# Sums of the landmark softmax and of the segment sums taken by VectorE instead of ScalarE's accumulators

## The chip, the cores and the metric

The kernel runs on the 8 cores of one Trainium2 chip. Each core works on all 32 images, with no exchange between cores, and writes 4 of them. The metric is device time in microseconds (us) of the slowest core. The engines are TensorE (PE, its weight loads PEld), VectorE (DVE), ScalarE (ACT), GpSimd (POOL) and SyncE (SP). Each runs its own queue in order, and waits on semaphores that the others raise.

## The reference, cut to what matters

```python
x = x + _L0_conv_ref(_gn(x), ...)      # dynamic 3x3 convolution on group-normalised x
x = x + _L1_conv_ref(_gn(x), ...)      # Nystrom attention on the group-normalised result

# inside _L1_conv_ref, per image and head (8 heads of 16 channels, n = 48*48 = 2304 tokens, m = 64 landmarks)
q_land = q.reshape(b, h, m, l, d).mean(axis=3)      # means over segments of l = 36 tokens
k_land = k.reshape(b, h, m, l, d).mean(axis=3)
attn2 = softmax(einsum('bhid,bhjd->bhij', q_land, k_land), axis=-1)     # 64 x 64 per head
attn2_inv = moore_penrose_pinv(attn2)   # its start divides by a maximum over ALL images and heads
out = softmax(sim1) @ attn2_inv @ (softmax(sim3) @ v) + depthwise residual
```

The start value of the pseudo-inverse needs a maximum over the landmark softmaxes of all 32 images. So every core computes the convolution and the landmark softmax of all 32 images, and the rest for its own 4.

## The kernel before, in words

The kernel has three stages: `phase_conv` (to about 375 us of the trace), `phase_pinv` and `phase_attention`. The change lies in `phase_conv` alone. There five hand-written instruction streams, one for each engine, go through rounds `t = -3 .. 31`. A round is a software pipeline over images: it loads and measures image `t+3`, prepares the dynamic weights of `t+2`, convolves `t+1`, adds the residual of `t`, takes the segment sums of `t-1`, normalises the statistics of `t-2` and does the landmark softmax of `t-3`. Nothing but the text of each engine's function `one(t)` sets the order; the last round, `t = 31`, is written apart in `last_rounds()`, where the projections of attention are interleaved.

What one steady round does, in the order of each queue (lines are those of the profile):

- ACT: `image_mean` (L625, mean of image t+2 by an accumulator), `x1_mean_` (L637, the total of the 64 segment sums of image t-2 by an accumulator), three `f_out` (L647), `x1_square` (L632), `softmax_exp` (L673, four exponentials of 64 columns, each with an accumulator that is read into `SM`), `y_out` (L655), `image_square` (L620), `y_out`, `dynamic_weights` (L660, output `Wd`), `landmarks_out` (L665, output `qk`). In the trace each accumulator shows as an ACTIVATION_READ_ACCUMULATOR of its own.
- DVE: two `residual` (L399); in rounds t = 7, 11, .., 27 a `column_max` (L479) between them; `statistics` (L405 to L412, then L420 and L422); one `maxima` (L431); `scale` (L438 `wcs`, L443 `xl`); `score_max` (L469); two `residual`; `landmark_sums` (L459, output `lsum`); `tap_factors` (L449 to L454); `softmax_factor` (L474, the reciprocal of `SM`); two `maxima`.
- POOL: `spread_keys` (L297, `kbd`, which waits for `qk`), `x1_half_1` (L277), `rstd` (L288, which `scale` waits for), `x1_half_2` (L283, which waits for `xl`), `image_half` (L270), `normalise` (L303, which waits for the reciprocal of L474).
- PE: `group_stats` (L842) waits for the two means of ACT, `x_mean` and `x1_mean`; before it stand two `f_chunk` (L814), behind it the third. `tap_weights` (L857) waits for the table of L454 and feeds L660. In the last round the projections of attention stand between these (L906, L908).

`v.drain()` on DVE makes the next instruction wait until the one in front has written its result. The means in `st` are combined over groups of channels by `group_stats`, and `statistics` turns them into variance and mean.

Of the kernel before, what the change touches and what calls it, by code (L numbers as in the profile page):

```python
# [137 lines left out]
def phase_conv(nc, g):  # L138
# [8 lines left out]
    with ExitStack() as ph:  # L147
# [16 lines left out]
        gm2, g2, v2, r2, mhalf = (t_(n, [C, 2]) for n in ("gm2", "g2", "v2", "r2", "mhalf"))  # L164
# [92 lines left out]
        def _(pool):  # L257
# [56 lines left out]
            p.memset(mhalf[:], -0.5)  # L314
            p.memset(st[:], 0.0)
# [76 lines left out]
        def _(dve):  # L392
# [9 lines left out]
            def statistics(t):  # L402

                dve.wait_ge(st_ps, turn(t))
                v.tensor_copy(gm2[:], pS[:, 0:2])  # L405
                v.tensor_scalar(gseg[:], pS[:, 1:2], float(SEG), None, ALU.mult)
                if here(t + 2):
                    v.tensor_scalar(nfb[:], pS[:, 0:1], -1.0, None, ALU.mult)
                v.drain()
                v.scalar_tensor_tensor(g2[:], pS[:, 0:2], 1.0, gm2[:], ALU.mult, ALU.mult)  # L410
                v.drain()
                v.scalar_tensor_tensor(v2[:], pS[:, 2:4], EPS, g2[:], ALU.add, ALU.subtract).then_inc(st_var, 1)  # L412
                if here(t + 2):
                    centre(t + 2)
# [18 lines left out]
            def scale(t):  # L433

                n, l = t + 2, t - 2
                dve.wait_ge(st_rstd, turn(t))
                if here(n):
                    v.tensor_scalar(wcs[:, n % 2, :], wc4[:, 0:CM], r2[:, 0:1], None, ALU.mult).then_inc(n_xs, 1)  # L438
                if here(l):
                    if l >= FIRST:  # L440
                        v.tensor_copy(R2[:, l - FIRST:l - FIRST + 1], r2[:, 1:2]).then_inc(d_factors, 1)
                        v.tensor_scalar(NM2[:, l - FIRST:l - FIRST + 1], gm2[:, 1:2], -1.0, r2[:, 1:2], ALU.mult, ALU.mult).then_inc(d_factors, 1)
                    v.tensor_scalar(xl[:], lsum[:, l % 2, :], gseg[:], r2[:, 1:2], ALU.subtract, ALU.mult).then_inc(l_xl, 1)  # L443
# [11 lines left out]

            def landmark_sums(b):

                dve.wait_ge(x1_half, b + 1)
                v.tensor_reduce(lsum[:, b % 2, :], sum2[:], axis=AX.X, op=ALU.add).then_inc(x1_sums, 1)  # L459

            def last_sums(b):

                v.drain()
                v.tensor_reduce(lsum[:, b % 2, :], X1[:, b % MINE, :].rearrange("p (m s) -> p m s", s=SEG), axis=AX.X, op=ALU.add).then_inc(x1_sums, 1)

# [40 lines left out]
            def statistics_pair():  # L506
# [3 lines left out]
                v.tensor_copy(gm2[:], means)  # L510
                v.tensor_scalar(gsegp[:], means, float(SEG), None, ALU.mult)
# [5 lines left out]
            def scale_pair():  # L517
# [7 lines left out]
                v.scalar_tensor_tensor(NM2[:, first:first + 2], gm2[:], -1.0, r2[:], ALU.mult, ALU.mult)  # L525
# [85 lines left out]
        def _(act):  # L611
# [22 lines left out]
            def x1_mean_(b):  # L634

                act.wait_ge(x1_sums, b + 1)
                a.activation(junkl[:, b % 2], lsum[:, b % 2, :], ACT.Copy, scale=1.0 / N, accum_out=st[:, b % 2, 1:2]).then_inc(x1_mean, 1)  # L637

# [28 lines left out]
            def softmax_exp(y):  # L667
# [4 lines left out]
                for p in range(PAIRS):  # L672
                    last = a.activation(ex[:, p, :], pL[:, 256 + LM * p:256 + LM * (p + 1)], ACT.Exp, bias=nmx[:, p:p + 1],  # L673
                                        accum_out=SM[:, y, p:p + 1])
# [46 lines left out]
            def last_rounds():  # L721
# [3 lines left out]
                x1_mean_(t - 2)  # L725
# [7 lines left out]
                x1_mean_(t)  # L733
                x1_mean_(t - 1)
# [21 lines left out]
            def one(t):  # L756
# [7 lines left out]
                if here(t - 2):  # L764
                    x1_mean_(t - 2)
# [1250 lines left out]
```

## Time and profile before

| | |
|---|---|
| runs shown | 729.48 us median of 3 (728.62 to 746.54) |
| the profiled execution | 729.89 us; span of its slowest core 728.1 us, 1.8 us around it |
| spans of the 8 cores | 723.9 to 728.1 us |
| busy over the span | PE 88%, DVE 74%, ACT 73%, POOL 49%, PEld 49% |
| steady rounds of the convolution | about 60 to 320 us of the span |

The span is shared by stages with different limits. In the slices of the page from about 55 to 310 us ACT is at 9 tenths or more in every slice, PE, DVE and POOL at 8 or 9; behind them the load of DVE, ACT and POOL falls. The granted TensorE clock in those slices is full (9 of 10 tenths or more, 1.00 in the windows). A timeline row gives start, duration, engine, line, operation and, in brackets, how long the engine stood idle before it and what released it. Rows of one engine may overlap: an instruction may start before the one in front has ended, so the cost of an instruction to its queue is the distance from its start to the next start.

### The profile page before, as it was taken

The numbers are of one execution on the slowest core, as the hardware profiler recorded it, in microseconds if no ns is written. First come the engines' busy times: TensorE is split into PE (matmuls) and PEld (weight loads), VectorE is DVE, ScalarE is ACT, GpSimd is POOL, SyncE is SP. The second block draws the span as 40 slices with busy tenths as digits, with TensorE's granted clock in tenths as the row PEclk, the third lists the DMA queues.
The fourth block names the chain that finished last, engine by engine and source line by source line (L and its number), as shares of the span: only waits on it lengthen the run. The fifth ranks groups of instructions, "written<-read, shape, count | busy, mean of one in ns | idle before, by whom it ended". The sixth has DMA issues, their size and how long they took to land. (4 is left out here: it accounts for less than half of the span.)

```text
span 728.1 us, 18297 instructions; the slowest of 8 cores (723.9 to 728.1 us)
## 1 busy us (share of the span) xinstructions
PE 637.4 (88%) x7050; PEld 359.7 (49%) x7050; DVE 539.1 (74%) x1143; ACT 528.8 (73%) x1184; POOL 359.1 (49%) x336
## 2 busy tenths in 40 slices
PE   0899898999999999996989997999899989998974
PEld 0444444444444444444468886544554455445521
DVE  2598888888888888867748997587458745874476
ACT  3589999999999999987647996665575557564630
POOL 2388988888988888875504530122012301221000
PEclk9999999999999999998889999999999999999998
DMA  8433333263333323100000000000100010001001
GB/s 249 146 133 131 132 131 112 86 189 132 132 131 131 105 101 124 67 1 1 1 1 1 1 1 2 3 1 1 67 3 1 1 67 3 1 1 66 5 0 66
DMA packets 7942, 45.96 MB, mean 63 GB/s; under 512 B 688, under 2 KB 2736, under 8 KB 3376
## 3 DMA queue, kind: packets, MB, share of 16 engines
q1 hardware_dynamic: 7856, 44.79, 17.8%
q8 instruction: 57, 0.93, 0.5%
q14 instruction: 29, 0.24, 0.1%
HBM read 40.07 MB, written 4.72 MB: 62 GB/s over the span
## 5 line engine op out<-in xcount | busy, mean ns | idle before, releaser
L827 PE MATMUL PS<-c_FP,c_Wd 128*64 128x288 f32 x768 | 108.3, 417 | 0.7 <-ACT c_FP L647 0.7
L399 DVE SCALAR_TENSOR_TENSOR X<-PS,c_bias_o,XV 128x576 f32<-128x576 f32 x128 | 98.3, 803 | 2.0 <-PE PS L796 2.0
L270 POOL TENSOR_TENSOR c_hx<-XV 128x1152 f32<-128x1152 f32 x32 | 86.5, 2702 | 2.4 <-DVE c_wcs L438 2.1
L431 DVE TENSOR_REDUCE c_raw<-XV 128x3 f32<-128x768 f32 x96 | 87.0, 930 | 0.0
L1498 DVE TENSOR_REDUCE M<-PS 128x8 bf16<-128x512 f32 x72 | 46.4, 686 | 51.1 <-PE PS L1742 51.1
L814 PE MATMUL PS<-XV,c_wcs 128*32 128x384 f32 (+1 forms) x768 | 78.3, 498 | 1.0 <-ACT c_FP L647 0.2
L1533 DVE RECIPROCAL rec<-PS 128x384 f32<-128x384 f32 x24 | 61.4, 2558 | 22.8 <-PE PS L1815 22.8
L277 POOL TENSOR_TENSOR c_sum<-X 128x1152 f32<-128x1152 f32 x31 | 71.0, 2289 | 4.9 <-issue 4.6
L620 ACT ACTIVATE junk<-XV 128x2304 bf16<-128x2304 f32 x32 | 68.9, 2152 | 3.4 <-DMA XV<-in_x 2.1
L1609 ACT ACTIVATE E<-PS 128x768 f32<-128x768 f32 x48 | 38.9, 823 | 43.1 <-PE PS L1787 43.1
L827 PEld LDWEIGHTS PS<-c_FP,c_Wd 128*64 128x64 f32 x768 | 52.1, 137 | 35.4 <-ACT c_FP L647 3.4
L647 ACT ACTIVATE c_FP<-PS,c_fb 128x384 f32<-128x384 f32 x96 | 53.7, 607 | 17.4 <-PE PS L814 17.4
L632 ACT ACTIVATE junk<-X 128x2304 bf16<-128x2304 f32 x31 | 65.5, 2113 | 0.0
L796 PE MATMUL PS<-c_Y,c_T 32*128 32x288 f32 x512 | 55.5, 447 | 1.3 <-DVE X L399 1.3
L283 POOL TENSOR_TENSOR c_sum<-c_sum 128x576 f32<-128x576 f32 x31 | 40.6, 1311 | 25.5 <-DVE c_xl L443 24.8
L1601 ACT ACTIVATE E<-PS 128x1024 f32<-128x1024 f32 x36 | 36.9, 1024 | 14.9 <-PE PS L1721 14.9
L1333 POOL COPY VH<-XV 32x408 f32<-32x408 f32 (+1 forms) x24 | 11.9, 494 | 64.2 <-ACT XV L1631 63.1
L1114 POOL TENSOR_SCALAR V<-Q 128x512 f32<-128x512 f32 x24 | 20.1, 837 | 43.6 <-DVE Q L1175 22.7
L1453 POOL TENSOR_TENSOR X<-X,Z 128x384 f32<-128x384 f32 x18 | 18.0, 998 | 46.0 <-ACT Z L1652 46.0
L625 ACT ACTIVATE c_junkm<-c_hx 128x1152 bf16<-128x1152 f32 x32 | 38.8, 1213 | 0.7 <-POOL c_hx L270 0.7
L673 ACT ACTIVATE c_ex<-PS,c_nmx 128x64 f32<-128x64 f32 x120 | 35.8, 313 | 4.8 <-DVE c_nmx L469 4.6
L796 PEld LDWEIGHTS PS<-c_Y,c_T 32*128 32x128 f32 x512 | 26.4, 183 | 20.6 <-issue 20.6
(227 smaller groups left out, 1501.8 us busy)
## 6 DMA issues: line engine op xcount, KB each, us to landing
XV<-in_x SPq DMA_DIRECT2D x32, 1152.0 KB, 5.2
out<-X SPq DMA_DIRECT2D x3, 1152.0 KB, 4.3
out<-X SPq DMA_DIRECT2D x1, 768.0 KB, 3.2
c_T<-in_tables SPq DMA_DIRECT2D x1, 609.5 KB, 10.8
TM<-in_skew SPq DMA_DIRECT2D x1, 512.0 KB, 8.0
TNP<-in_skew SPq DMA_DIRECT2D x1, 384.0 KB, 10.2
out<-X SPq DMA_DIRECT2D x1, 384.0 KB, 2.3
K<-in_consts SPq DMA_DIRECT2D x1, 377.0 KB, 8.9
```

The costliest lines, as they stand in the source:

```text
L270: p.tensor_tensor(hx[:], X[:, u % XRING, 0:N // 2], X[:, u % XRING, N // 2:N], ALU.add).then_inc(x_half, 1)
L277: p.tensor_tensor(sum1[:], seg[:, :, 0:SEG // 2], seg[:, :, SEG // 2:SEG], ALU.add)
L399: v.scalar_tensor_tensor(out_rows(X1[:, b % MINE, :], half, par), PS[:, O_BANK + par:O_BANK + par + 3:2, 0:YCOLS].rearrange("p h (i w) -> ...
L431: v.tensor_reduce(raw2[:, n % 2, KK * k:KK * (k + 1)], part, axis=AX.XY, op=ALU.max)
L620: a.activation(junk[:, int(u == 1)], src, ACT.Square, scale=N ** -0.5, accum_out=st[:, u % 2, 2:3])
L632: a.activation(sink, src, ACT.Square, scale=N ** -0.5, accum_out=st[:, b % 2, 3:4]).then_inc(x1_squared, 1)
L647: a.activation(FP[:, per * c:per * (c + 1), 1:WW + 1], PS[:, f_bank(c), F_COLS[c]].rearrange("p (i w) -> p i w", w=WW), ACT.Relu, bias=fb[ ...
L796: last = mm(PS[:, O_BANK + q, 0:YCOLS], wfz[rows, q, :], Y[rows, b % 2, YCOLS * half:YCOLS * (half + 1)], start=True, stop=True)
L814: last = mm(dst[:, WW * (first - per * c):WW * (last_ - per * c)], wcs[:, m % 2, :], rows[:, r0:r0 + 2 * (last_ - first) - 1:2, :], start= ...
L827: last = mm(PS[64 * h:64 * (h + 1), Y_BANK + half, Y_COLS], Wd[:, m % 2, 64 * dx:64 * (dx + 1)], FP[:, i0:i0 + 2 * per - 1:2, dx:dx + WW], ...
L1498: v.tensor_reduce(bass.AP(groups.tensor, groups.offset, [list(groups.ap[0]), [ROWS, PAIRS], [1, 2]]), PS[:, AUX[bank], :].rearrange("p (g ...
L1533: v.reciprocal(rec[:], PS[:, DEN_BANK, 0:CW])
```

## The change

Five accumulators of ACT go, in each round: the four exponentials lose `accum_out`, and `x1_mean_` is removed with its function. DVE gets two reductions: `softmax_factor` sums the four rows of 64 exponentials into `SM` and drains ahead of the reciprocal, and a new `total` drains and sums the 64 segment sums into `st`. Because `total` leaves a sum where there was a mean, the factor 1/N goes into the operations that follow: `gm2` is multiplied by a small tile `per_n` (set by two memsets at the start), and three immediates change. `statistics_pair` and `scale_pair` of the last round change in the same way; the two softmaxes of the last pair of images keep their accumulators.

```diff
+            p.memset(per_n[:, 0:1], 1.0)
+            p.memset(per_n[:, 1:2], float(N) ** -2)
...
             def statistics(t):
-                v.tensor_copy(gm2[:], pS[:, 0:2])
-                v.tensor_scalar(gseg[:], pS[:, 1:2], float(SEG), None, ALU.mult)
+                v.tensor_tensor(gm2[:], pS[:, 0:2], per_n[:], ALU.mult)
+                v.tensor_scalar(gseg[:], pS[:, 1:2], float(SEG) / N, None, ALU.mult)
...
+            def total(b, slot):
+
+                v.drain()
+                v.tensor_reduce(st[:, b % 2, 1:2], lsum[:, slot, :], axis=AX.X, op=ALU.add).then_inc(x1_mean, 1)
+
             def landmark_sums(b):
 
                 dve.wait_ge(x1_half, b + 1)
                 v.tensor_reduce(lsum[:, b % 2, :], sum2[:], axis=AX.X, op=ALU.add).then_inc(x1_sums, 1)
+                total(b, b % 2)
 
             def last_sums(b):
...
+                total(b, b % 2)
...
             def softmax_factor(y):
 
                 dve.wait_ge(l_exp, y + 1)
+                v.tensor_reduce(SM[:, y, :], ex[:], axis=AX.X, op=ALU.add)
+                v.drain()
                 v.reciprocal(RC[:, y, :], SM[:, y, :]).then_inc(l_rc, 1)
...
-            def x1_mean_(b):
-
-                act.wait_ge(x1_sums, b + 1)
-                a.activation(junkl[:, b % 2], lsum[:, b % 2, :], ACT.Copy, scale=1.0 / N, accum_out=st[:, b % 2, 1:2]).then_inc(x1_mean, 1)
...
-                    last = a.activation(ex[:, p, :], pL[:, 256 + LM * p:256 + LM * (p + 1)], ACT.Exp, bias=nmx[:, p:p + 1],
-                                        accum_out=SM[:, y, p:p + 1])
+                    last = a.activation(ex[:, p, :], pL[:, 256 + LM * p:256 + LM * (p + 1)], ACT.Exp, bias=nmx[:, p:p + 1])
...
                 norm(0)
-                x1_mean_(t - 2)
                 norm(1)
...
                 softmax_exp(t - 3)
-                x1_mean_(t)
-                x1_mean_(t - 1)
                 landmarks_out(t - 2)
...
-                if here(t - 2):
-                    x1_mean_(t - 2)
```

The queue of DVE in a steady round of the program before, from `scale` to the first of the two late `maxima` (L438 `scale`, L459 `landmark_sums`, L449 to L454 `tap_factors`, L474 `softmax_factor`):

```order
L438 TENSOR_SCALAR c_wcs<-c_T,c_r 128x32
L443 TENSOR_SCALAR c_xl<-c_lsum,c_gseg,c_r 128x64
L469 TENSOR_REDUCE c_nmx<-PS 128x4
L399 SCALAR_TENSOR_TENSOR X<-PS,c_bias_o,XV 128x12x48 x2
L459 TENSOR_REDUCE c_lsum<-c_sum 128x64
L449 TENSOR_TENSOR c_fb<-PS,c_T 128x1
L450 TENSOR_TENSOR PS<-PS,c_T 18x128
L452 SCALAR_TENSOR_TENSOR PS<-PS,c_T 18x128
L454 TENSOR_TENSOR c_T<-PS,c_T 18x128
L474 RECIPROCAL RC<-SM 128x4
```

The same place of DVE's queue in the changed program (lines have moved: L440 is `scale`, L466 `landmark_sums`, L461 `total`, L483 and L485 `softmax_factor`):

```order
L440 TENSOR_SCALAR c_wcs<-c_T,c_r 128x32
L445 TENSOR_SCALAR c_xl<-c_lsum,c_gseg,c_r 128x64
L478 TENSOR_REDUCE c_nmx<-PS 128x4
L401 SCALAR_TENSOR_TENSOR X<-PS,c_bias_o,XV 128x12x48 x2
L466 TENSOR_REDUCE c_lsum<-c_sum 128x64
L461 TENSOR_REDUCE c_st<-c_lsum 128x1
L451 TENSOR_TENSOR c_fb<-PS,c_T 128x1
L452 TENSOR_TENSOR PS<-PS,c_T 18x128
L454 SCALAR_TENSOR_TENSOR PS<-PS,c_T 18x128
L456 TENSOR_TENSOR c_T<-PS,c_T 18x128
L483 TENSOR_REDUCE SM<-c_ex 128x4
L485 RECIPROCAL RC<-SM 128x4
```

Two reductions have come in, L461 ahead of the tap factors and L483 ahead of the reciprocal; nothing else has changed places.

The queue of ACT in the same round before, from the exponentials to the next round's `f_out`:

```order
L673 ACTIVATE c_ex,SM<-PS,c_nmx 128x64 x4
L655 COPY c_Y<-PS 128x288
L620 ACTIVATE junk,c_st<-XV 128x2304
L655 COPY c_Y<-PS 128x288
L660 ACTIVATE c_Wd<-PS 128x192
L665 COPY c_qk<-PS 128x128
L625 ACTIVATE c_junkm,c_st<-c_hx 128x1152
L637 ACTIVATE c_junkl,c_st<-c_lsum 128x64
L647 ACTIVATE c_FP<-PS,c_fb 128x8x48 x3
```

And in the changed program:

```order
L679 ACTIVATE c_ex<-PS,c_nmx 128x64 x4
L661 COPY c_Y<-PS 128x288
L631 ACTIVATE junk,c_st<-XV 128x2304
L661 COPY c_Y<-PS 128x288
L666 ACTIVATE c_Wd<-PS 128x192
L671 COPY c_qk<-PS 128x128
L636 ACTIVATE c_junkm,c_st<-c_hx 128x1152
L653 ACTIVATE c_FP<-PS,c_fb 128x8x48 x3
```

The second output `SM` of the exponentials is gone, and with L637 the step between `image_mean` and `f_out`; the order of the rest is the same.

## Rows read from the trace of the kernel before

**Rows 1.** Windows view, 20 us: busy time (instructions) of PE, PEld, DVE, ACT, POOL; clock, DMA
```profile
200.00:220.00 20.00, 18.73 (x210) 9.60 (x208) 17.44 (x47) 19.00 (x47) 17.44 (x13) 1.00 0.34 120
```

**Rows 2.** Timeline of one steady round, POOL: start, us, engine, line, operation, [idle, releaser]
```profile
157.21 1.04 POOL L297 TENSOR_TENSOR c_kbd<-c_qk,c_pmask 128x512 f32<-128x512 f32 x1 [0.26 <-ACT c_qk L665]
...
224.79 0.62 POOL L303 TENSOR_TENSOR XALL<-c_ex,RC 128x256 f32<-128x256 f32 x1
225.67 1.04 POOL L297 TENSOR_TENSOR c_kbd<-c_qk,c_pmask 128x512 f32<-128x512 f32 x1 [0.26 <-ACT c_qk L665]
...
230.66 1.31 POOL L283 TENSOR_TENSOR c_sum<-c_sum 128x576 f32<-128x576 f32 x1 [0.84 <-DVE c_xl L443]
```

**Rows 3.** Timeline of ACT and PE in a steady round
```profile
230.92 0.30 ACT L673 ACTIVATE c_ex<-PS,c_nmx 128x64 f32<-128x64 f32 x1
231.12 0.20 ACT L673 ACTIVATION_READ_ACCUMULATOR c_ex<-PS,c_nmx 128x1 f32 x1
231.21 0.31 ACT L673 ACTIVATE c_ex<-PS,c_nmx 128x64 f32<-128x64 f32 x1
...
234.75 0.37 ACT L660 ACTIVATE c_Wd<-PS 128x192 f32<-128x192 f32 x1
...
236.27 0.30 ACT L637 ACTIVATE c_junkl<-c_lsum 128x64 f32<-128x64 f32 x1
236.51 1.10 ACT L647 ACTIVATE c_FP<-PS,c_fb 128x384 f32<-128x384 f32 x2
...
236.92 0.24 PE L842 MATMUL PS<-c_st,K 128*32 128x4 f32 x8 [0.63 <-ACT c_junkl L637]
...
238.11 0.58 ACT L647 ACTIVATE c_FP<-PS,c_fb 128x384 f32<-128x384 f32 x1 [0.50 <-PE PS L814]
```

**Rows 4.** Timeline of DVE in a steady round
```profile
229.85 0.24 DVE L438 TENSOR_SCALAR c_wcs<-c_T,c_r 128x32 f32<-128x32 f32 x1 [0.60 <-POOL c_r L288]
...
232.01 0.74 DVE L459 TENSOR_REDUCE c_lsum<-c_sum 128x64 f32<-128x576 f32 x1
232.67 0.15 DVE L449 TENSOR_TENSOR c_fb<-PS,c_T 128x1 f32<-128x1 f32 x1
...
233.09 0.29 DVE L452 SCALAR_TENSOR_TENSOR PS<-PS,c_T 18x128 f32<-18x128 f32 x1
233.45 0.28 DVE L454 TENSOR_TENSOR c_T<-PS,c_T 18x128 f32<-18x128 f32 x1
233.66 0.15 DVE L474 RECIPROCAL RC<-SM 128x4 f32<-128x4 f32 x1
...
237.22 0.16 DVE L405 COPY c_gm<-PS 128x2 f32<-128x2 f32 x1 [0.26 <-PE PS L842]
```

**Rows 5.** Groups by line of DVE: reductions, out<-in xcount | busy us, mean ns
```profile
L469 DVE TENSOR_REDUCE c_nmx<-PS 128x4 f32<-128x256 f32 x30 | 12.5, 417 | 0.0
L1129 DVE TENSOR_REDUCE cm<-cs 128x1 f32<-128x128 f32 x1 | 0.3, 286 | 0.1
L479 DVE TENSOR_REDUCE RM<-PS 128x1 f32<-128x256 f32 x8 | 3.2, 406 | 1.7 <-PE PS L889 1.7
```

**Rows 6.** Timeline of round t = 29, where DVE, POOL and ACT wait on each other
```profile
321.75 0.15 DVE L474 RECIPROCAL RC<-SM 128x4 f32<-128x4 f32 x1
...
322.09 0.61 POOL L303 TENSOR_TENSOR XALL<-c_ex,RC 128x256 f32<-128x256 f32 x1 [2.04 <-DVE RC L474]
...
322.50 0.33 ACT L660 ACTIVATE c_Wd<-PS 128x192 f32<-128x192 f32 x1 [0.97 <-PE PS L857]
```

**Rows 7.** Timeline of the last two rounds, t = 30 and 31
```profile
329.65 0.41 PE L866 MATMUL PS<-c_xl,W 128*128 128x64 f32 x2 [0.16 <-ACT c_ex L673]
...
336.80 1.30 POOL L283 TENSOR_TENSOR c_sum<-c_sum 128x576 f32<-128x576 f32 x1 [0.16 <-issue]
...
337.30 1.14 DVE L443 TENSOR_SCALAR c_xl<-c_lsum,c_gseg,c_r 128x64 f32<-128x64 f32 x1
...
342.60 1.65 PE L906 MATMUL PS<-W,XV 128*128 128x128 f32 x6 [1.16 <-DVE XV L485]
```

More of the change, by code:

```diff
@@ L163, in phase_conv @@
         st = t_("st", [C, 2, 4])
-        gm2, g2, v2, r2, mhalf = (t_(n, [C, 2]) for n in ("gm2", "g2", "v2", "r2", "mhalf"))
+        gm2, g2, v2, r2, mhalf, per_n = (t_(n, [C, 2]) for n in ("gm2", "g2", "v2", "r2", "mhalf", "per_n"))
         gseg = t_("gseg", [C, 1])
@@ L441, in scale @@
                         v.tensor_copy(R2[:, l - FIRST:l - FIRST + 1], r2[:, 1:2]).then_inc(d_factors, 1)
-                        v.tensor_scalar(NM2[:, l - FIRST:l - FIRST + 1], gm2[:, 1:2], -1.0, r2[:, 1:2], ALU.mult, ALU.mult).then_inc(d_factors, 1)
+                        v.tensor_scalar(NM2[:, l - FIRST:l - FIRST + 1], gm2[:, 1:2], -float(N), r2[:, 1:2], ALU.mult, ALU.mult).then_inc(d_factors, 1)
                     v.tensor_scalar(xl[:], lsum[:, l % 2, :], gseg[:], r2[:, 1:2], ALU.subtract, ALU.mult).then_inc(l_xl, 1)
@@ L509, in statistics_pair @@
                 means, squares = (pS[:, 0:8].rearrange("p (i k) -> p i k", k=4)[:, :, k] for k in (1, 3))
-                v.tensor_copy(gm2[:], means)
-                v.tensor_scalar(gsegp[:], means, float(SEG), None, ALU.mult)
+                v.tensor_scalar(gm2[:], means, float(N) ** -2, None, ALU.mult)
+                v.tensor_scalar(gsegp[:], means, float(SEG) / N, None, ALU.mult)
                 v.drain()
@@ L524, in scale_pair @@
                 v.tensor_copy(R2[:, first:first + 2], r2[:])
-                v.scalar_tensor_tensor(NM2[:, first:first + 2], gm2[:], -1.0, r2[:], ALU.mult, ALU.mult)
+                v.scalar_tensor_tensor(NM2[:, first:first + 2], gm2[:], -float(N), r2[:], ALU.mult, ALU.mult)
             def score_max_pair(i):
```

## The prediction

> **What bounds the kernel now.** I read the windows view first, to see which engine is full where the change lies. In a 20 us window of the steady rounds ACT is busy 19.00 us, PE 18.73, DVE 17.44 and POOL 17.44 [rows 1]. ACT leads, but no engine is far behind, so what ACT gives up is worth only as much as the next loop allows. The timeline then shows how the loops hang together. `spread_keys` on POOL starts at 157.21 and, seven rounds later, at 225.67 [rows 2], so a round takes 9.78 us. The loop that sets this is ACT's: `group_stats` on PE stands idle 0.63 us for `x1_mean_` of ACT, and ACT then stands idle 0.50 us for the third `f_chunk` behind `group_stats` [rows 3]. So ACT waits on PE for what PE waited for from ACT.
>
> The other engines have little slack against these 9.78 us. POOL waits 0.26 us for ACT's `qk`; its longer wait of 0.84 us, for `xl` of DVE, is no slack, since `xl` stands behind POOL's own `rstd` [rows 2]. So the loop POOL, DVE, POOL needs 9.78 - 0.26 = 9.52 us. DVE waits 0.60 us for `rstd` and 0.26 us for `group_stats` [rows 4], so its own queue needs 9.78 - 0.86 = 8.92 us. One number more is needed, the cover behind the reciprocal. I measure from `wcs`, at which `scale` starts, since POOL, PE and DVE all hang on it once a round. The reciprocal starts 233.66 - 229.85 = 3.81 us after `wcs` [rows 4]. `normalise` on POOL starts at 224.79 with no idle time in front, 5.06 us ahead of the next `wcs`, so 9.78 - 5.06 = 4.72 us after its own [rows 2, 4]. Where POOL did wait for the reciprocal, it started 322.09 - 321.75 = 0.34 us after the reciprocal's start [rows 6]. The reciprocal may therefore come 4.72 - 3.81 - 0.34 = 0.57 us later before POOL stops for it.
>
> **What ACT is relieved of.** An exponential and its accumulator read take 231.21 - 230.92 = 0.29 us from start to start, 0.09 of it the read (231.12 to 231.21); `x1_mean_` takes 236.51 - 236.27 = 0.24 us [rows 3]. Without the four reads and `x1_mean_` ACT's loop is 0.24 + 4 x 0.09 = 0.60 us shorter. If a bare exponential needs only the 0.15 us that are left of those 0.24 when the read's 0.09 goes, it is 0.24 + 4 x 0.14 = 0.80 us. ACT's loop then needs 8.98 to 9.18 us and no longer sets the round.
>
> **What DVE gets.** Instructions on DVE overlap by about 0.07 us where nothing lies between: L454 lasts 0.28 us and the reciprocal starts 0.21 us after it. Where a drain stands between, the next start comes 0.07 us behind the end: L452 lasts 0.29 us, L454 starts 0.36 us after it [rows 4]. A reduction of 256 elements takes 417 ns, one of 128 takes 286 ns [rows 5], so about 1.02 ns an element, and one of 64 about 286 - 65 = 221 ns. Both reductions are in these sizes, though the 256 of the row come from PSUM and here from SBUF.
>
> - `total`: L459 now holds the queue 0.66 us (232.01 to 232.67) for 0.74 us of work [rows 4]. With the drain it holds it 0.74 + 0.08 = 0.82, which is 0.16 more, and the reduction holds it 0.22 - 0.07 = 0.15. Together 0.31 us.
> - `softmax_factor`: 0.42 us for the reduction and 0.08 for its drain, 0.50 us.
> - `gm2` by `per_n` in place of a copy, and the changed immediates: two elements, nothing. The two memsets lie ahead of the first image's arrival. That `x1_mean` comes a round earlier from DVE costs nothing; PE asks for it later.
>
> Sum: 0.81 us a round on DVE. From below, without any cost of the drains, it is 0.15 + 0.35 = 0.50 us. From above, with no overlap at all and a drain on both sides of each reduction, it is 0.46 + 0.58 = 1.04 us. I take 0.81, since drains in the same queue show their 0.07 on each occasion.
>
> A rule speaks for less. The Trainium skill, page "VectorE: DVE Perf Modes", section "The DRAIN you can't avoid", says that every DVE instruction is followed by a flush before the next starts, so that an explicit drain would add nothing; the additions would then be the bare 0.22 + 0.42 = 0.64 us, an estimate from that rule and the same rows, and the time would be about 727 us. The starts in the rows contradict it here: L449 starts 0.08 us ahead of the end of L459.
>
> **The sum.** With 0.81 us more in front of it, the reciprocal comes 0.81 - 0.57 = 0.24 us too late for POOL. `normalise` stands ahead of `spread_keys`, `x1_half_1` and `rstd` in POOL's queue, and `scale` on DVE waits for `rstd`, so the whole loop is stretched by 0.24 us. On the other side the wait of 0.26 us for `qk` goes, if `qk` comes earlier: the loop is 9.78 - 0.26 + 0.24 = **9.76 us**. `qk` stands behind `Wd` on ACT, and `Wd` stands behind the tap table of DVE, which comes 0.31 us later; in round 29 `Wd` starts 322.50 - 321.75 = 0.75 us after the instruction behind the table [rows 6], so here at 3.81 + 0.31 + 0.75 = 4.87 us after `wcs`, against 234.75 - 229.85 = 4.90 now [rows 3, 4]. That is just early enough: `normalise` then ends later than `qk` arrives. DVE's own queue needs 8.92 + 0.81 = 9.73 us, almost the same, and its waits are all but gone. With a `column_max` (406 ns [rows 5], 0.33 from start to start) it needs 10.06 us; now these rounds take 9.78 as well, since DVE's waits absorb them.
>
> The rounds with both reductions and with `maxima` are t = 3 to 28, 26 of them, 6 with a `column_max`: 20 x (9.76 - 9.78) + 6 x (10.06 - 9.78) = +1.3 us. Then the end. In round 29 `Wd` already waits for the tap table, 0.97 us [rows 6]: +0.31. In round 30 PE waits for the exponentials [rows 7]: -0.36. In round 31 PE waits 1.16 us for a copy of DVE that has two `total`s in front of it [rows 7]: +0.62. Together +0.6 us. The stages behind do the same as before. The sum is 729.89 + 1.3 + 0.6 = 731.8 us for the profiled execution, whose time is its span of 728.1 and 1.8 around it; the median shown is 0.4 below it, so **731.3 us**.
>
> **The rivals.**
>
> - *ACT's relief comes through.* ACT has the highest busy time and its loop is the one that closes [rows 1, 3]. If VectorE's additions vanished in its waits, 26 rounds x 0.60 to 0.80 us would give 709 to 714 us. Against it: POOL's loop alone needs 9.52 us [rows 2], so rounds of 9.18 aren't to be had by this change. The Trainium skill, "Perfetto Trace Analysis", section "Identifying the Most-Contended Engine", says to take the engine with the highest occupancy as the bottleneck and to relieve it first; by that rule this rival is the forecast. Chance 0.05.
> - *The additions are cheap.* At 0.50 us they stay under the cover of 0.57. POOL's loop of 9.52 us sets the round, DVE's with `column_max` is 9.75: 20 x (-0.26) + 6 x (-0.03) = -5.4 us, about 725 us. For it speaks only that the sizes are read from other reductions. Chance 0.20.
> - *The additions are dear.* At 1.04 us the reciprocal is 0.47 late: 9.99 us, with `column_max` 10.29: 20 x 0.21 + 6 x 0.51 = +7.3, with the end 738 us. Chance 0.17.
> - *A stall between DVE and POOL (slower).* L443 took 1.14 us, for 64 elements, where it met `x1_half_2` on POOL: it started at 337.30 and POOL ran from 336.80 to 338.10 [rows 7], so 0.80 us passed until POOL was done. The new reductions run beside `image_half`. If one of them were held up so in each round, the cost is 26 x 0.80 = 20.8 us: 752 us. It decides from 14.6 / 26 = 0.56 us a round on. Against it: the reduction L459 stands in the same place, beside POOL's work, and takes 0.74 us for 576 elements [rows 4], what its size asks for at 1.02 ns an element and 0.15 us at the start. The Trainium skill, "SBUF — State Buffer", in its list on reading the diagram of ports, says that a DVE instruction in a two-port mode or with two SBUF inputs and one of GpSimd lock each other out for the whole instruction; the 1.14 us agree, and a reduction has one input. Chance 0.06.
>
> **How the numbers follow.** The forecast as worked out has 0.52, the others as given. The predicted time is that of the forecast, 731.3 us. The range runs from the cheap to the dear case, 725 to 738 us, whose prices are bounds, and leaves out the two far rivals (0.11 together) and some 0.07 for what the end of the stage may do beyond the terms above. Within 2% (14.6 us, about what a measurement of this kernel can tell from no change) lie the forecast and the two near rivals: 0.89. Faster by over 2%: 0.05, the first rival. Slower by over 2%: 0.06, the stall.
>
> **What the changed profile would show.** ACT's busy time in a 20 us window falls by about 2 us or more, and ACT now waits, for `nmx` ahead of the exponentials and for PE ahead of `Wd`. `group_stats` no longer names L637. The idle time of `scale` for `rstd` shrinks from 0.60 towards nothing, that of `spread_keys` for `qk` from 0.26 to nothing, and `normalise` waits for the reciprocal, which it does not now. L461 takes about 0.22 us and L483 about 0.42. Rounds are 9.76 us, with a step of 0.3 us in every fourth. Wrong would be: rounds at 9.5 us or below (the additions fitted under the cover), `normalise` without a wait, or a new reduction that takes over 0.6 us (the stall).

## The result, and the profile after

The changed kernel takes 735.46 us (median of 20 runs, 732.12 to 766.85) against 729.41 us of the kernel before (20 runs on the same chip). The ratio is 1.0068, with a 95% interval of 1.0052 to 1.0084: 0.7% slower. The execution of 766.85 us had one die at a granted clock of 0.86 to 0.88, and the ratios here and below leave out executions of that kind. The median lies inside the predicted range of 725 to 738 us, 4.2 us above the predicted 731.3. The profiled execution took 736.5 us, with a span of 734.7.

The windows view of the slowest core, in the same 20 us as [rows 1] (columns as there):

```profile
200.00:220.00 20.00, 18.38 (x212) 9.72 (x212) 18.85 (x53) 17.90 (x35) 17.49 (x13) 1.00 0.34 120
```

ACT fell from 19.00 to 17.90 us, DVE rose from 17.44 to 18.85, POOL stands where it was. The engine with the highest share was relieved, and the kernel is not faster. The timeline of POOL in two steady rounds, the place of [rows 2]:

```profile
227.26 0.62 POOL L303 TENSOR_TENSOR XALL<-c_ex,RC 128x256 f32<-128x256 f32 x1 [0.25 <-DVE RC L485]
227.85 1.04 POOL L297 TENSOR_TENSOR c_kbd<-c_qk,c_pmask 128x512 f32<-128x512 f32 x1
...
232.84 1.31 POOL L283 TENSOR_TENSOR c_sum<-c_sum 128x576 f32<-128x576 f32 x1 [0.84 <-DVE c_xl L445]
...
236.99 0.61 POOL L303 TENSOR_TENSOR XALL<-c_ex,RC 128x256 f32<-128x256 f32 x1 [0.25 <-DVE RC L485]
```

`spread_keys` (L297) has lost its wait of 0.26 us for `qk`, and `normalise` (L303) has got one of 0.25 us for the reciprocal. One wait has taken the place of another in the same queue. The round is 236.99 - 227.26 = 9.73 us, against 9.78 before. The timeline of DVE, the place of [rows 4]:

```profile
232.04 0.24 DVE L440 TENSOR_SCALAR c_wcs<-c_T,c_r 128x32 f32<-128x32 f32 x1
...
234.20 0.74 DVE L466 TENSOR_REDUCE c_lsum<-c_sum 128x64 f32<-128x576 f32 x1
235.03 0.22 DVE L461 TENSOR_REDUCE c_st<-c_lsum 128x1 f32<-128x64 f32 x1
235.17 0.15 DVE L451 TENSOR_TENSOR c_fb<-PS,c_T 128x1 f32<-128x1 f32 x1
...
236.16 0.40 DVE L483 TENSOR_REDUCE SM<-c_ex 128x4 f32<-128x256 f32 x1
236.63 0.18 DVE L485 RECIPROCAL RC<-SM 128x4 f32<-128x4 f32 x1
...
241.76 0.24 DVE L440 TENSOR_SCALAR c_wcs<-c_T,c_r 128x32 f32<-128x32 f32 x1
```

`wcs` no longer waits for `rstd`. From `wcs` to the reciprocal are now 236.63 - 232.04 = 4.59 us, 0.78 more than the 3.81 of before. The parts: `total` holds the queue from L466 to L451 for 0.97 us, against 0.66 for L459 alone [rows 4], so 0.31 more; L483 with its drain takes 236.63 - 236.16 = 0.47. The whole loop closes on these rows: 4.59 to the reciprocal, 236.99 - 236.63 = 0.36 on to `normalise`, 241.76 - 236.99 = 4.77 from there to the next `wcs`, 9.72 in all. ACT, the place of [rows 3]:

```profile
232.87 0.93 ACT L679 ACTIVATE c_ex<-PS,c_nmx 128x64 f32<-128x64 f32 x4
233.67 0.42 ACT L661 COPY c_Y<-PS 128x288 f32<-128x288 f32 x1
...
236.91 0.33 ACT L666 ACTIVATE c_Wd<-PS 128x192 f32<-128x192 f32 x1 [0.42 <-PE PS L857]
237.14 0.26 ACT L671 COPY c_qk<-PS 128x128 f32<-128x128 f32 x1
```

The four exponentials hold the queue for 233.67 - 232.87 = 0.80 us, 0.20 each instead of 0.29, so a read cost the 0.09 us that was reckoned. Of the 0.60 us a round that ACT saves, 0.42 now go into a wait ahead of `Wd`. The prediction had also looked for 2 us or more less on ACT in the window, where 1.1 came, and for a wait of the exponentials for `nmx`, which these rows do not have.

So the steady rounds are a little shorter, and the time is lost elsewhere. The next table gives the distances between the starts of `scale` (the row of `wcs`; round t runs from the `scale` of t to that of t + 1) as medians over the eight cores of the profiled executions, in us, with the median span of a core. It has all kernels of the experiments below, too.

| kernel | rounds 3 to 10 | rounds 11 to 28 | rounds 29, 30 | last round, `scale` to `scale` of the pair | from there to the end | span |
|---|---|---|---|---|---|---|
| before | 80.38 | 176.00 | 19.19 | 14.00 | 376.59 | 725.5 |
| after | 82.19 | 176.44 | 19.65 | 15.06 | 376.13 | 729.0 |
| relief only | 80.38 | 170.96 | 18.99 | 14.27 | 375.48 | 720.25 |
| softmax sums alone | 80.70 | 172.33 | 18.99 | 14.16 | 377.08 | 722.9 |
| total alone | 80.00 | 176.23 | 19.49 | 14.63 | 376.73 | 726.7 |
| late total | 79.83 | 171.45 | 18.98 | 14.16 | 375.66 | 718.6 |
| extra ahead | 84.76 | 182.10 | 19.94 | 15.06 | 377.33 | 738.7 |
| extra behind | 82.18 | 179.62 | 19.30 | 15.07 | 378.05 | 734.15 |
| memsets early | 78.26 | 176.43 | 19.65 | 15.06 | 378.72 | 727.75 |
| last round on ACT | 82.17 | 176.43 | 19.65 | 14.45 | 377.03 | 729.65 |
| late total, memsets early | 76.25 | 171.43 | 18.98 | 14.16 | 375.66 | 716.1 |
| before, memsets early | 78.26 | 176.12 | 19.19 | 14.00 | 375.21 | 722.75 |
| before, tiles shifted | 79.88 | 176.00 | 19.18 | 14.00 | 376.44 | 723.65 |

After against before: +1.81, +0.44, +0.46 and +1.06, together 3.77 us in the convolution rounds. Nearly half of it lies in rounds 3 to 10, which the prediction took for rounds like the others. They are not, though they lie from 60 to 140 us of the span, in what was counted above as steady rounds. The timeline of POOL there, before:

```profile
116.17 0.60 POOL L303 TENSOR_TENSOR XALL<-c_ex,RC 128x256 f32<-128x256 f32 x1
116.72 0.77 POOL L387 MEMSET VH<- 128x816 f32 x1
117.46 1.03 POOL L297 TENSOR_TENSOR c_kbd<-c_qk,c_pmask 128x512 f32<-128x512 f32 x1
...
126.34 0.65 POOL L303 TENSOR_TENSOR XALL<-c_ex,RC 128x256 f32<-128x256 f32 x1
```

and after:

```profile
117.77 0.61 POOL L303 TENSOR_TENSOR XALL<-c_ex,RC 128x256 f32<-128x256 f32 x1 [0.26 <-DVE RC L485]
118.32 0.78 POOL L389 MEMSET VH<- 128x816 f32 x1
119.06 1.04 POOL L297 TENSOR_TENSOR c_kbd<-c_qk,c_pmask 128x512 f32<-128x512 f32 x1
...
128.20 0.61 POOL L303 TENSOR_TENSOR XALL<-c_ex,RC 128x256 f32<-128x256 f32 x1 [0.26 <-DVE RC L485]
```

In each of the rounds 0 to 10 POOL clears a tile for a later stage (L387, L389 after), between `normalise` and `spread_keys`. Before, that work stood where POOL otherwise waits for `qk`: no wait of L297 shows, and the round was already 126.34 - 116.17 = 10.17 us. So there was no wait left that an earlier `qk` could give back, and the late reciprocal comes on top: 128.20 - 117.77 = 10.43 us.

The +0.44 of rounds 11 to 28 looks odd beside steady rounds that got shorter. It comes from three rounds: 12, 24 and 25 of the changed kernel take 0.12, 0.28 and 0.36 us longer than the rounds beside them, 0.76 in all. In round 25 DVE stands idle and no wait explains it:

```profile
284.45 0.22 DVE L461 TENSOR_REDUCE c_st<-c_lsum 128x1 f32<-128x64 f32 x1 [0.44 <-issue]
```

A pause of 0.20 us stands in round 12 ahead of L424, and in round 24 `normalise` starts 0.65 us behind the reciprocal's start instead of 0.36. The two pauses of DVE stand at the same instruction on all eight cores.

### The profile page after: what moved, and what is told of

The parts are those of the page before. It is cut to its first block and busy times, and to the rows that moved or that the text cites. A ratio compares the mean times of both kernels' runs of the same rounds, so it can differ in the third digit from the quotient of the medians.

```text
span 734.7 us, 18239 instructions; the slowest of 8 cores (727.3 to 734.7 us)
## 1 busy us (share of the span) xinstructions
PE 635.6 (87%) x7050; PEld 361.4 (49%) x7050; DVE 556.5 (76%) x1205; ACT 514.9 (70%) x1000; POOL 357.8 (49%) x338
## 5 line engine op out<-in xcount | busy, mean ns | idle before, releaser
L1498 DVE TENSOR_REDUCE M<-PS 128x8 bf16<-128x512 f32 x72 | 46.4, 686 | 53.3 <-PE PS L1742 53.3
L270 POOL TENSOR_TENSOR c_hx<-XV 128x1152 f32<-128x1152 f32 x32 | 84.1, 2630 | 2.3 <-DVE c_wcs L440 2.0
L814 PEld LDWEIGHTS PS<-XV,c_wcs 128*32 128x32 f32 x768 | 23.4, 111 | 27.0 <-issue 17.1
```

Source lines behind the costliest of these rows:

```text
L270: p.tensor_tensor(hx[:], X[:, u % XRING, 0:N // 2], X[:, u % XRING, N // 2:N], ALU.add).then_inc(x_half, 1)
L814: last = mm(dst[:, WW * (first - per * c):WW * (last_ - per * c)], wcs[:, m % 2, :], rows[:, r0:r0 + 2 * (last_ - first) - 1:2, :], start= ...
L1498: v.tensor_reduce(bass.AP(groups.tensor, groups.offset, [list(groups.ap[0]), [ROWS, PAIRS], [1, 2]]), PS[:, AUX[bank], :].rearrange("p (g ...
```

## The experiments

The theory: a round of the steady state is set by the loop POOL, DVE, POOL, in which DVE's additions count from the point at which they use up the cover of 0.57 us behind the reciprocal; what ACT saves is worth the 0.26 us wait of `spread_keys` for `qk`, and nothing where a memset fills that wait. The rivals are that ACT's relief counts in full, that DVE's time counts wherever it stands, and that the losses have some other cause.

**Relief only.** The five accumulators go and nothing comes to DVE. From the kernel before; the sums of the landmark softmax (replaced by a constant) and the second mean of the group norm are left out.

```diff
+            p.memset(SM[:], 32.0)
...
-                                        accum_out=SM[:, y, p:p + 1])
...
-                x1_mean_(t - 2)
...
-                    pe.wait_ge(x1_mean, l + 1)
+                    pe.wait_ge(x1_sums, l + 1)
```

> The kernel before with ScalarE's five accumulators taken out and nothing put on VectorE: the four exponentials have no accumulator, x1_mean_ is gone, PE waits for the segment sums instead, and SM holds a constant. So the softmax is not normalised by its own sums and the second group normalisation's mean is left at zero; the time is that of ScalarE's relief alone. Loop theory (POOL and VectorE together need 9.52 us a round, whatever ScalarE does): rounds without a memset on POOL fall from 9.78 to 9.52 us, rounds with one stay at 9.96 and 10.20 us, some 17 x 0.26 = 4.4 us less, about 725 us. Rival (ScalarE's loop sets the round, so its relief of 0.60 to 0.80 us comes through): 709 to 714 us.

Measured: 725.12 us, ratio 0.9908 (0.9874 to 0.9943). The starts of `wcs` on DVE in its timeline:

```profile
225.40 0.24 DVE L439 TENSOR_SCALAR c_wcs<-c_T,c_r 128x32 f32<-128x32 f32 x1 [0.65 <-POOL c_r L288]
...
234.89 0.24 DVE L439 TENSOR_SCALAR c_wcs<-c_T,c_r 128x32 f32<-128x32 f32 x1 [0.65 <-POOL c_r L288]
```

Rounds are 9.49 us, DVE still waits 0.65 for `rstd`, and rounds 3 to 10 have not moved (80.38 in both). Even with no cost at all on the other side, 0.60 us less of ACT's loop are worth 0.29 us a round, and nothing where the memsets stand. The rival of 709 to 714 us is out, and with it, for this kernel, the rule of the Trainium skill ("Perfetto Trace Analysis", section "Identifying the Most-Contended Engine") by which the engine of the highest occupancy is the bottleneck: ACT was that engine, at 19.00 of 20 us, and the others stood too close behind.

**Softmax sums alone, total alone.** Each half of the change for itself. The first adds to the kernel before only this (and takes `accum_out` from the exponentials, as the change does):

```diff
             def softmax_factor(y):
                 dve.wait_ge(l_exp, y + 1)
+                v.tensor_reduce(SM[:, y, :], ex[:], axis=AX.X, op=ALU.add)
+                v.drain()
```

> Only the softmax half of the change: VectorE sums the exponentials, x1_mean_ stays on ScalarE. Loop theory: the reciprocal comes 0.50 us later, which is under the cover of 0.57, so POOL does not wait for it and memset rounds stay at 9.96 and 10.20 us; rounds without one fall to about 9.55 us; 17 x 0.23 = 4 us less, about 726 us, and the last round costs nothing. Rival (each reduction on VectorE costs what it lasts, cover or not): 26 x 0.4 more than the relief gives, above 735 us.

The second is the changed kernel with these two instructions out again and the accumulators of the exponentials back.

> Only the segment half of the change: total on VectorE, x1_mean_ gone from ScalarE, the accumulators of the exponentials kept. Loop theory: 0.31 us on VectorE is under the cover, but the tap table comes 0.31 us later, and with it Wd and qk on ScalarE, so rounds stay near 9.75 us and memset rounds at 9.96 and 10.20; the last rounds cost 0.5 to 1 us as in the whole change; 729 to 731 us. Rival (the losses of the whole change come from total): 733 us or more.

Measured: 728.91 us, ratio 0.9972 (0.9948 to 0.9995), and 729.99 us, 0.9982 (0.9959 to 1.0004). In the timeline of the softmax sums alone:

```profile
227.82 0.24 DVE L438 TENSOR_SCALAR c_wcs<-c_T,c_r 128x32 f32<-128x32 f32 x1 [0.17 <-POOL c_r L288]
231.63 0.40 DVE L474 TENSOR_REDUCE SM<-c_ex 128x4 f32<-128x256 f32 x1
232.10 0.18 DVE L476 RECIPROCAL RC<-SM 128x4 f32<-128x4 f32 x1
...
237.31 0.24 DVE L438 TENSOR_SCALAR c_wcs<-c_T,c_r 128x32 f32<-128x32 f32 x1 [0.17 <-POOL c_r L288]
```

The reciprocal stands 4.28 us after `wcs`, 0.47 later than before, and the round is 9.49 us, as short as with nothing on DVE: 0.47 is under the cover of 0.57. The time was expected at 726 and came out 3 us higher (the kernel before took 730.38 on this chip). The rounds are about as expected (176.00 - 172.33 = 3.7 us less in rounds 11 to 28), and the rest lies outside them: 377.08 behind the last round, and more cores with a dip of the clock (26 of 64 core spans; told below). In the total alone `spread_keys` still waits for `qk`, which again comes late since the accumulators of the exponentials are back:

```profile
225.06 1.04 POOL L297 TENSOR_TENSOR c_kbd<-c_qk,c_pmask 128x512 f32<-128x512 f32 x1 [0.27 <-ACT c_qk L669]
...
234.79 1.04 POOL L297 TENSOR_TENSOR c_kbd<-c_qk,c_pmask 128x512 f32<-128x512 f32 x1 [0.27 <-ACT c_qk L669]
```

Its 0.31 us are under the cover as well. Neither half delays `normalise`; both together (0.78) do.

**Late total.** The changed kernel with `total` behind `softmax_factor` instead of ahead of the tap factors, without its drain, since other instructions now lie between.

```diff
             def total(b, slot):
-                v.drain()
                 v.tensor_reduce(st[:, b % 2, 1:2], lsum[:, slot, :], axis=AX.X, op=ALU.add).then_inc(x1_mean, 1)
...
             def landmark_sums(b):
...
-                total(b, b % 2)
...
                     softmax_factor(t - 3)
+                if here(t - 1):
+                    total(t - 1, (t - 1) % 2)
```

> The whole change with total moved behind the reciprocal, without its drain (tap_factors drains in between); in the last round both totals stand behind the reciprocal too. Loop theory: the reciprocal comes 0.50 us later in place of 0.81, under the cover, so normalise on POOL does not wait; memset rounds go back from 10.18 and 10.43 to 9.96 and 10.20 us, other rounds to VectorE's own 9.57 us (9.73 now); about 4 us less than the whole change, 730 to 732 us. Rival (only the length of VectorE's queue counts): 0.16 us of drain in the rounds without a memset and nothing in the rounds with one, 733 us.

Measured: 722.96 us, ratio 0.9889 (0.9845 to 0.9932). Timeline of DVE:

```profile
225.90 0.24 DVE L440 TENSOR_SCALAR c_wcs<-c_T,c_r 128x32 f32<-128x32 f32 x1
...
229.72 0.40 DVE L480 TENSOR_REDUCE SM<-c_ex 128x4 f32<-128x256 f32 x1
230.19 0.18 DVE L482 RECIPROCAL RC<-SM 128x4 f32<-128x4 f32 x1
230.28 0.19 DVE L460 TENSOR_REDUCE c_st<-c_lsum 128x1 f32<-128x64 f32 x1
...
235.32 0.24 DVE L440 TENSOR_SCALAR c_wcs<-c_T,c_r 128x32 f32<-128x32 f32 x1
```

The reciprocal stands 4.29 us after `wcs`, and the round is 9.42 us, shorter than the 9.57 that was expected. That was a miss on the good side: the reckoning of DVE's own queue, from the prediction, was too long. The 9.42 agree with the loop of POOL, the 9.49 of the relief alone less 0.07 (see the tiles shifted, below). The time was expected at 730 to 732 us: against the changed kernel the table has 8.9 us less up to the pair's `scale` where about 4 were forecast, 5.0 of them in rounds 11 to 28, and dips of the clock are rarer here (1 of 32 core spans). The same two reductions, one of them behind the reciprocal and without its drain, make a faster kernel out of a slower one.

**The same instruction ahead and behind.** A reduction of 256 elements into a tile that nobody reads, in one kernel ahead of `softmax_factor`'s own two instructions (the first line added), in the other behind the reciprocal (the second).

```diff
                 dve.wait_ge(l_exp, y + 1)
+                v.tensor_reduce(dum[:], K[:, 0:PAIRS * LM].rearrange("p (a j) -> p a j", a=PAIRS), axis=AX.X, op=ALU.add)
                 v.tensor_reduce(SM[:, y, :], ex[:], axis=AX.X, op=ALU.add)
                 v.drain()
                 v.reciprocal(RC[:, y, :], SM[:, y, :]).then_inc(l_rc, 1)
+                v.tensor_reduce(dum[:], K[:, 0:PAIRS * LM].rearrange("p (a j) -> p a j", a=PAIRS), axis=AX.X, op=ALU.add)
```

> The whole change with one more reduction of 256 elements (of a constant, into a spare tile) ahead of the two instructions of softmax_factor: 0.33 us more on VectorE in front of the reciprocal, the output is untouched. Cover theory: the reciprocal comes 0.33 us later and POOL waits that much longer, in every round from t = 3 to 30, memset rounds too: 10.06 us in place of 9.73, 10.51 and 10.76 in place of 10.18 and 10.43; 28 x 0.33 = 9.2 us more, about 745 us. Rival (VectorE has idle time left in its rounds, and place does not matter): 0 to 4 us more, the same as with the reduction behind.

> The same extra reduction placed behind the reciprocal. Cover theory: the reciprocal is on time as before, memset rounds stay at 10.18 and 10.43 us; VectorE's own queue grows from 9.55 to 9.88 us and sets the other rounds, 9.88 in place of 9.73, and 10.2 with a column_max; 13 x 0.15 + 5 x 0.33 = 3.6 us more, about 739 us. Rival (only the length of VectorE's queue counts): the same time as with the reduction ahead, 745 us.

Measured: ahead 743.03 us, ratio 1.0211 (1.0174 to 1.0249); behind 738.87 us, 1.0139 (1.0119 to 1.0159). The memset of POOL in successive rounds, ahead:

```profile
118.55 0.78 POOL L390 MEMSET VH<- 128x816 f32 x1
...
129.29 0.78 POOL L390 MEMSET VH<- 128x816 f32 x1
```

and behind:

```profile
117.93 0.78 POOL L390 MEMSET VH<- 128x816 f32 x1
...
128.37 0.78 POOL L390 MEMSET VH<- 128x816 f32 x1
```

Ahead of the reciprocal the 0.32 us come through everywhere: 129.29 - 118.55 = 10.74 instead of 10.43, and 10.03 in the steady rounds instead of 9.72. Behind it they cost nothing in the rounds with a memset (10.44) and 0.15 in the others (9.87), where DVE has no wait left. That gives the length of DVE's own queue, which no row of before shows: 9.87 - 0.32 = 9.55 us in the changed kernel.

**Memsets early.** The tiles are cleared at the start, where POOL waits for the first load, and no longer in rounds 0 to 10. Once from the changed kernel, once from the kernel before.

```diff
+            for tile in blocks:
+                p.memset(tile[:], 0.0)
...
-                if 0 <= t < len(blocks):
-                    p.memset(blocks[t][:], 0.0)
```

> The whole change with the eleven memsets of POOL moved from the rounds t = 0 to 10 to the start, where POOL waits for the first load. If those rounds lose 0.22 us each because the memset stands in POOL's loop and leaves no wait for qk that could be given back, they fall from 10.18 and 10.43 to 9.73 us: 5 x 0.45 + 3 x 0.70 = 4.4 us less, and 0.3 each in the rounds 0 to 2 at most; about 731 us. Rival (these rounds are long for the loads of the images): no change, 735 us.

> The kernel before, with the memsets of POOL at the start and nothing else. ScalarE's loop of 9.78 us sets the rounds t = 3 to 10 then: 8 x 9.78 = 78.2 us in place of 80.38, about 727.5 us. So of the 1.81 us that these rounds lost by the change next to nothing should be left without the memsets (78.26 us with the change). Rival (these rounds are long for another reason): 729.5 us.

Measured: from the changed kernel 732.29 us (about 731 expected), ratio 1.0045 (1.0029 to 1.0061); from the kernel before 726.95 us, 0.9961 (0.9941 to 0.9982). Rounds 3 to 10 take 78.26 us in both (table above): without the memsets the change makes no difference there, and with them it makes 1.81. In the first, POOL's timeline shows `normalise` 134.07 - 124.34 = 9.73 us apart in that stretch, as in the steady rounds:

```profile
124.34 0.61 POOL L303 TENSOR_TENSOR XALL<-c_ex,RC 128x256 f32<-128x256 f32 x1 [0.24 <-DVE RC L485]
...
134.07 0.61 POOL L303 TENSOR_TENSOR XALL<-c_ex,RC 128x256 f32<-128x256 f32 x1 [0.25 <-DVE RC L485]
```

**Last round on ACT.** The changed kernel with the two totals and the sums of two exponential blocks back on ACT's accumulators in the last round alone, where ACT has time.

```diff
+            def x1_total_(b):
+                act.wait_ge(x1_sums, b + 1)
+                a.activation(junkl[:, b % 2], lsum[:, b % 2, :], ACT.Copy, accum_out=st[:, b % 2, 1:2]).then_inc(x1_mean, 1)
...
-                softmax_exp(t - 3)
+                softmax_exp(t - 3, True)
+                x1_total_(t)
+                x1_total_(t - 1)
```

> The whole change, but the last round as before: ScalarE takes the totals of the last two images and the sums of the last two softmaxes by its accumulators, VectorE does not. If the 1.06 us that the last round lost are the two totals and the reduction in front of values_out on VectorE, the distance from the last scale to the pair's goes back from 15.06 to 14.00 us, and the rounds before stay: 734 us. Rival (the last round is longer because it starts in another state): 15.0 us again, 735 us.

Measured: 733.37 us, ratio 1.0059 (1.0042 to 1.0076), which the time alone doesn't separate from the 1.0068 of the whole change. The last round falls from 15.06 to 14.45, not to the 14.00 of before. So DVE's sums in front of the copy are 0.61 us of the 1.06. The total alone agrees: its last round is 14.63, 0.63 more than before, with an `xl` of 1.14 us as before. The other 0.45 shows in the timeline of this kernel's last round:

```profile
339.92 1.29 POOL L283 TENSOR_TENSOR c_sum<-c_sum 128x576 f32<-128x576 f32 x1 [0.16 <-issue]
...
339.98 1.57 DVE L445 TENSOR_SCALAR c_xl<-c_lsum,c_gseg,c_r 128x64 f32<-128x64 f32 x1
```

`xl` starts just behind `x1_half_2` of POOL and takes 1.57 us instead of the 0.31 of other rounds. In the changed kernel it is the same (the timeline of its last round):

```profile
340.28 1.29 POOL L283 TENSOR_TENSOR c_sum<-c_sum 128x576 f32<-128x576 f32 x1 [0.16 <-issue]
340.35 1.57 DVE L445 TENSOR_SCALAR c_xl<-c_lsum,c_gseg,c_r 128x64 f32<-128x64 f32 x1
...
346.69 1.65 PE L906 MATMUL PS<-W,XV 128*128 128x128 f32 x6 [2.38 <-DVE XV L496]
```

Before, POOL had a lead of 0.50 us over `xl`, which took 1.14 [rows 7]; now it has one of 0.07. In all three, `xl` ends 0.34 or 0.35 us after POOL's instruction does (here 341.92 against 341.57), so it does its own 0.31 us behind POOL. The two meet in this way because here POOL doesn't wait for `xl`. The wait of PE behind it has grown from 1.16 us [rows 7] to 2.38.

**Late total, memsets early.** Both remedies in one kernel: the edits of the two experiments above.

> The change with total behind the reciprocal and the eleven memsets of POOL at the start. By the loops: no wait of POOL for the reciprocal, no memset in POOL's loop, so the rounds t = 3 to 10 take 9.42 us too (9.88 and 10.13 with late total alone, 79.83 us for the eight): 8 x 9.42 + 0.6 for two with a column_max = 76.0 us, 3.8 us less than late total alone; 719 us, 2 us more if more cores show a lower clock. Rival (the two edits meet the same wait and don't add): 723 us.

Measured: 719.18 us, ratio 0.9860 (0.9833 to 0.9888), 1.4% faster than the kernel before and, by the two ratios to the kernel before, each on its own chip, 0.9860 / 1.0068 = 0.979 of the changed one. Its steady rounds are 9.42 us. The spans of its cores:

```profile
die 0 (median of its cores): 716.0 us, clock 0.987
die 1 (median of its cores): 716.1 us, clock 0.986
```

**Tiles shifted.** The changed kernel has one more tile of 8 bytes a partition (`per_n`), so all that is allotted behind it stands 8 bytes further on. This kernel is the one before with such a tile that nobody uses.

```diff
-        gm2, g2, v2, r2, mhalf = (t_(n, [C, 2]) for n in ("gm2", "g2", "v2", "r2", "mhalf"))
+        gm2, g2, v2, r2, mhalf, spare = (t_(n, [C, 2]) for n in ("gm2", "g2", "v2", "r2", "mhalf", "spare"))
```

> The kernel before with one spare tile of 8 bytes a partition, unused, at the place where the change puts per_n, so that all later tiles of the stage lie 8 bytes further on. If the place of the tiles makes image_half on POOL last 2.63 us in the changed kernel and 2.70 before, it lasts 2.63 here; if something on VectorE does, 2.70. The time is that of the kernel before, 729 us, or 0.5 us less.

Measured once: 726.51 us, which by itself decides nothing. Its groups by line (durations as min/median/max in ns) show what does:

```profile
L270 POOL TENSOR_TENSOR c_hx<-XV x32: 2613/2636/2657, 10.4 to 306.8; 128x1152 f32<-128x1152 f32 x32
```

The same group in the kernel before:

```profile
L270 POOL TENSOR_TENSOR c_hx<-XV x32: 2662/2702/2733, 10.8 to 310.2; 128x1152 f32<-128x1152 f32 x32
```

The same instruction on the same sizes is 0.07 us shorter, and rounds 3 to 10, in which POOL has no wait, are 0.50 us shorter in all. The changed kernel has the 2.63 too. So its loss in those rounds, 1.81 us, is 2.31 by the change and 0.50 given back by the place of the tiles. The place moves the cover, too: POOL comes to `normalise` 0.07 us earlier, so in the changed kernel the cover is 0.50 and not 0.57, and the reciprocal is 0.78 - 0.50 = 0.28 us late. That agrees with 2.31 / 8 = 0.29 us a round.

## Why the prediction was right or wrong

What held:

- **Which loop closes.** ACT's relief is worth what POOL's wait for `qk` gives (0.29 us a round in the relief alone), and the first rival fell.
- **The additions.** 0.81 us were forecast ahead of the reciprocal, 0.78 measured: 0.31 for `total` as forecast, 0.47 for 0.50. By the rule weighed there (the Trainium skill, "VectorE: DVE Perf Modes", section "The DRAIN you can't avoid") it would have been 0.64. The rows show otherwise: L451 starts 0.08 us ahead of the end of L461, while L485 starts 0.07 behind the end of L483, with the written drain between. Those drains do cost. The same section of the Trainium skill adds that a next instruction that is not held starts earlier, and L451 agrees with that.
- **The cover, in kind.** Two reductions that each fit under it do not fit together, and a further 0.32 ahead of the reciprocal costs 0.31. That the wait of 0.25 us stands so close to the forecast 0.24 is in part luck: the additions were 0.03 smaller, and the cover 0.07 smaller by the place of the tiles, so the reciprocal is 0.28 late, while the idle time shown counts from the end of an instruction that POOL would have overlapped by 0.03 to 0.05. The steady round was forecast at 9.76 and is 9.72 to 9.73.
- **No stall in the steady rounds.** L461 and L483 take 0.22 and 0.40 us beside `image_half`, as their sizes ask.

What failed:

- **"20 x (9.76 - 9.78) + 6 x (10.06 - 9.78)", one price for all 26 rounds.** The sum multiplied one steady round by rounds that were not alike. Rounds 3 to 10 took 9.96 (memset of 0.52 us) or 10.21 us (0.78), with no wait for `qk` to give back, so the late reciprocal came there with nothing against it: 10.18 and 10.43. Forecast for these eight, two with a `column_max`: 6 x (-0.02) + 2 x 0.28 = +0.44 us; measured +1.81. For rounds 11 to 28, four with a `column_max`, the forecast was +0.84; the measured +0.44 is 0.76 for the three long rounds less some 0.3 that the others gained. The pair of kernels with early memsets shows it: the 1.81 becomes zero. The trace of before had a hint that the prediction passed over: POOL is busy 18.00 us in the window from 100 to 120, more than the 17.44 of [rows 1], and the memset rows are in the same queue as [rows 2].
- **"DVE's own queue needs 8.92 + 0.81 = 9.73 us."** Mis-sized: 9.55 by the extra instruction behind the reciprocal. The bracketed idle time counts from the end of the instruction in front, but where DVE doesn't wait, the next instruction starts 0.07 us or more ahead of that end, so that each wait hid a little more slack than its number (2 x 0.07 of the 0.18 us; another 0.03 is that the additions are 0.78 and not 0.81). A `column_max` round was forecast at 10.06 and is 9.88, which is 9.55 and the 0.33 of the `column_max`. Here the miss went in the kernel's favour, 0.18 us a round; the late total gained by it, too (9.42 for 9.57).
- **The end, "Together +0.6 us".** Rounds 29 and 30 were forecast at +0.31 and -0.36; measured +0.46 for the two. Round 29 grew by 0.66, not 0.31: on every core a pause of DVE of 0.43 us that no wait explains stands there in front of L454. Without it the 0.31 holds: the total alone, which has no pause in that round, grew by 0.31, and the extra reduction behind has no pause there either and takes 19.30 us for the two rounds in place of 19.65. The gain of round 30 came out at 0.19 us, and at 0.20 with the relief only, so here 0.36 was too much for the exponentials. The last round was forecast at +0.62, the two totals in front of the copy; they cost 0.61, as their way back to ACT shows, and 0.45 more came from `xl`, which POOL held for its whole instruction. The stall between DVE and POOL was a rival of the prediction, for the new reductions in each round; it happened at an old instruction, once. The page "SBUF — State Buffer" of the Trainium skill, in its list on reading the diagram of ports, says of a DVE instruction in a two-port mode or with two SBUF inputs and one of GpSimd that the later one is blocked until the other is done. The three rows of `xl` agree with it, as they end 0.34 to 0.35 us behind POOL; in which mode `xl` ran no run shows.
- **From the rounds to the median.** The queues account for 3.77 us and the median moved by 6.05. The metric is the slowest of eight cores. In the runs of the changed kernel 35 of 152 core spans had a mean granted clock under 0.9805, and these spans were 733.1 us in the mean, the others 728.9. Of the kernel before 20 of 296 had it, with 725.1 to 725.3 for the others. So a core without the dip lost 3.6 to 3.8 us, as the queues say. A dip goes with about 4 us more, and 17 of these 19 executions had a core with one, against 18 of the 37 of the kernel before; the two without took 732.12 and 733.47 us. That accounts for the rest of the median; it is reckoned from the spans, and no run changed the clock alone. The spans of two cores of the profiled execution:

```profile
core 6: 727.3 us, clock 0.983
core 7: 734.7 us, clock 0.978
```

The windows view at the start of the attention stage, core 6 and then core 7 (the eighth column is the granted clock):

```profile
449.90:456.50 6.60, 6.42 (x178) 4.03 (x170) 3.86 (x6) 5.68 (x9) 0.00 (x0) 1.00 0.02 5
...
449.90:456.50 6.60, 5.71 (x92) 3.43 (x96) 2.99 (x6) 3.67 (x5) 0.00 (x0) 0.50 0.01 2
```

The clock of core 7 is at its lower level of 1.2 GHz here; in the 6.8 us before, at full clock, PE was busy 5.14 us. Over this stretch core 7 falls 2.3 us further behind core 6, counted by the starts of the same DVE instructions (3.39 us behind at L1159 on 443.31 of core 6, 5.70 at L1498 on 452.60), and 1.6 more around 696 us, where its clock is 0.50 again. Some 3.4 of its 7.4 us were there long before, within the first 35 us of the span. Why more cores of the changed kernel dip stays open. The best kernel, which has the same two reductions, had 1 of 40, so the reductions by themselves are not enough for it; but of the changed kernel with the memsets early 24 of 32 core spans had it, and with the last round on ACT 21 of 32, where these spans are longer by only 2.0 and 1.1 us.

Of the 3.77 us in the queues the sum had 1.9. That 735.46 still lies between 725 and 738 us is owed to the width of the range: its upper end was the price of additions of 1.04 us, and these were 0.78.

## What to carry to other kernels

In a software pipeline an addition is priced by its place in the loop: measure how much later each hand-over may come, add up all that is put ahead of it, and place the rest behind it. Here 0.31 and 0.47 us were each free under a cover of 0.50 to 0.57, cost 0.3 a round together (9.72 against 9.42), and were free again when one of them stood behind the hand-over and without its drain. Before a steady round is multiplied, the distances of all rounds should be read; rounds in which other work fills the wait that is to be given back pay in full.

## What the runs showed of the hardware that was not expected

- The POOL instruction L270 took 2.70 us or 2.63 us by the place of its tiles alone, 8 bytes of difference.
- A DVE instruction of 0.31 us took 1.57 us where it started 0.07 us behind one of POOL, and ended 0.35 us after that one.
- DVE paused for 0.2 to 0.47 us a few times in a span, with no wait shown. A pause stands at the same instruction on all eight cores of an execution, and at other places in programs with other instructions in DVE's queue; the row of round 29 in the changed kernel:

```profile
324.41 0.29 DVE L454 SCALAR_TENSOR_TENSOR PS<-PS,c_T 18x128 f32<-18x128 f32 x1 [0.43 <-issue]
```

The kernel before has such a row too (0.45 us at 129.75, in front of L412), where DVE's wait for `rstd` takes it up and the round is no longer than its neighbours. Where no wait takes it up the round grows, by 0.36 us in round 25 of the changed kernel; what makes it was not tried.
